# Expert stages with stationary weights, no transposes between the two products, and the slot result copied by ScalarE

## The diff under test

In up, the expert's weights become the stationary operand and the transposed rows the moving one, 128 columns of weights at a time. The hidden tile then stands in PSUM with its features on the partitions, as down reads it, and the stage hid (transposes and the copy back) is dropped. The copy of the slot's result from PSUM moves from VectorE to ScalarE. The semaphore slot_y is split into slot_w (weights, product) and slot_y (result). The tables get new times: among other things the row transposes are sorted earlier. The diff, without the lines of the event table and without blank lines:

```diff
         ("scatter", 0, dict(pool=86.023)), ("scatter", 1, dict(pool=107.868)), ("scatter", 2, dict(pool=117.436)),
         ("scatter", 3, dict(pool=141.747))],
     PH_M0: [
-        ("load", 0, dict(sp=0.00)), ("rows", 0, dict(pe=3.39, act=3.81)), ("weights", 0, dict(dve=2.84)),
-        ("up", 0, dict(pe=4.83, act=5.91)), ("hid", 0, dict(pe=6.73, act=6.94)),
-        ("down", 0, dict(pe=8.29, dve=9.64)), ("store", 0, dict(sp=10.34))],
+        ("load", 0, dict(sp=0.000)), ("rows", 0, dict(pe=2.000, act=3.330)), ("up", 0, dict(pe=4.134, act=5.733)),
+        ("weights", 0, dict(dve=4.159)), ("down", 0, dict(pe=5.768, act=7.704)), ("store", 0, dict(sp=8.004))],
     PH_Q: [
         ("load", 0, dict(sp=0.000, pool=2.000)), ("combine", 0, dict(dve=2.359)), ("store", 0, dict(sp=3.360)),
         ("stats", 0, dict(dve=3.700, pool=10.576)), ("rows", 0, dict(pe=7.994, act=3.787)),
...
         ("store", 0, dict(sp=85.083)), ("places", 0, dict(dve=117.578)), ("scatter", 0, dict(pool=127.320)),
         ("scatter", 1, dict(pool=127.660)), ("scatter", 2, dict(pool=140.442)), ("scatter", 3, dict(pool=140.753))],
     PH_M1: [
-        ("load", 0, dict(sp=0.00)), ("rows", 0, dict(pe=6.95, act=8.19)), ("weights", 0, dict(dve=6.15)),
-        ("up", 0, dict(pe=8.93, act=10.55, dve=10.70)), ("hid", 0, dict(pe=14.19, act=15.86)),
-        ("down", 0, dict(pe=19.23, dve=20.49)), ("store", 0, dict(sp=21.19))],
+        ("load", 0, dict(sp=0.000)), ("rows", 0, dict(pe=2.000, act=3.417)), ("weights", 0, dict(dve=4.684)),
+        ("up", 0, dict(pe=5.476, act=7.101, dve=12.530)), ("down", 0, dict(pe=10.827, act=12.130)),
+        ("store", 0, dict(sp=12.430))],
     PH_O: [
         ("load", 0, dict(sp=0.00, pool=0.00)), ("combine", 0, dict(dve=5.86)), ("store", 0, dict(sp=6.56))],
 }
 ROUTING = ("collect", "choose", "ranks", "ranked", "places", "scatter")
-BEAT = {PH_A: 17.500, PH_M0: 2.176, PH_Q: 3.800, PH_B: 8.300, PH_C: 14.000, PH_M1: 3.724, PH_O: 2.200}
+BEAT = {PH_A: 17.500, PH_M0: 1.600, PH_Q: 3.800, PH_B: 8.300, PH_C: 14.000, PH_M1: 2.900, PH_O: 2.200}
 def timetable(phase, engine):
...
                             sp.wait_ge(S["slot_ps"][t], counter(phase, r - 1)("slot_ps", 0, "rows"))
                         sp.dma_start(h[:, t], rows_at(m["rows"], first)).then_inc(S["slot_in"][t], 16)
                     if name == "store":
-                        sp.wait_ge(S["slot_y"][t], at("slot_y", 0, "y"))
+                        sp.wait_ge(S["slot_y"][t], at("slot_y"))
                         sp.dma_start(rows_at(m["out"], r * (G * P) + t * P), o[:, t]).then_inc(S["slot_out"][t], 16)
                 run(sp, "sp", phase, stage)
...
                         act.wait_ge(S["slot_ps"][t], at("slot_ps", 0, "up"))
                         nc.scalar.activation(big[:, t, 0:m["F"]], lo(t)[:, 0:m["F"]],
                                              ACT.Gelu if phase == PH_M0 else ACT.Silu).then_inc(S["slot_act"][t], 1)
-                    if name == "hid":
-                        act.wait_ge(S["slot_ps"][t], at("slot_ps", 0, "hid"))
-                        nc.scalar.activation(big[:, t, 1024:1024 + m["F"]], lo(t)[:, 0:m["F"]], ACT.Copy)\
-                            .then_inc(S["slot_act"][t], 1)
+                    if name == "down":
+                        if not (isinstance(r, int) and r == 0):
+                            act.wait_ge(S["slot_out"][t], counter(phase, r - 1)("slot_out"))
+                        act.wait_ge(S["slot_ps"][t], at("slot_ps", 0, "y"))
+                        nc.scalar.activation(o[:, t], hi(t)[:, 0:C], ACT.Copy).then_inc(S["slot_y"][t], 1)
                 run(act, "act", phase, stage)
...
                         pe.wait_ge(S["slot_in"][t], at("slot_in"))
                         if not (isinstance(r, int) and r == 0):
-                            pe.wait_ge(S["slot_y"][t], counter(phase, r - 1)("slot_y", 0, "y"))
+                            pe.wait_ge(S["slot_y"][t], counter(phase, r - 1)("slot_y"))
                         nc.tensor.transpose(hi(t)[:, 0:P], h[:, t], ident[:, :]).then_inc(S["slot_ps"][t], 1)
                     if name == "up":
-                        pe.wait_ge(S["slot_y"][t], at("slot_y", 0, "weights"))
+                        pe.wait_ge(S["slot_w"][t], at("slot_w", 0, "weights"))
                         pe.wait_ge(S["slot_act"][t], at("slot_act", 0, "rows"))
-                        for i in range(up // min(up, 512)):
-                            n = min(up, 512)
-                            last = nc.tensor.matmul(bank[2 * t + i][:, 0:n], hT[:, t],
-                                                    expert_w[:, t, i * n:(i + 1) * n], start=True, stop=True)
+                        for i in range(up // P):
+                            last = nc.tensor.matmul(bank[2 * t + i // 4][:, i % 4 * P:(i % 4 + 1) * P],
+                                                    expert_w[:, t, i * P:(i + 1) * P], hT[:, t], start=True, stop=True)
                         last.then_inc(S["slot_ps"][t], 1)
-                    if name == "hid":
+                    if name == "down":
                         if phase == PH_M1:
-                            pe.wait_ge(S["slot_y"][t], at("slot_y", 0, "hid"))
+                            pe.wait_ge(S["slot_w"][t], at("slot_w", 0, "hid"))
                         else:
                             pe.wait_ge(S["slot_act"][t], at("slot_act", 0, "act"))
                         for i in range(F // P):
-                            last = nc.tensor.transpose(lo(t)[:, i * P:(i + 1) * P], big[:, t, i * P:(i + 1) * P],
-                                                       ident[:, :])
-                        last.then_inc(S["slot_ps"][t], 1)
-                    if name == "down":
-                        pe.wait_ge(S["slot_act"][t], at("slot_act", 0, "hid"))
-                        for i in range(F // P):
-                            last = nc.tensor.matmul(hi(t)[:, 0:C], big[:, t, 1024 + i * P:1024 + (i + 1) * P],
+                            last = nc.tensor.matmul(hi(t)[:, 0:C], big[:, t, i * P:(i + 1) * P],
                                                     expert_w[:, t, up + i * P:up + (i + 1) * P],
                                                     start=(i == 0), stop=(i == F // P - 1))
                         last.then_inc(S["slot_ps"][t], 1)
...
                             v.wait_ge(S["slot_ps"][t], counter(phase, r - 1)("slot_ps", 0, "y"))
                         nc.vector.tensor_copy(expert_w[:, t, 0:up], m["w1"][:, bass.ds(e * up, up)])
                         nc.vector.tensor_copy(expert_w[:, t, up:up + F], m["w2"][:, bass.ds(e * F, F)])\
-                            .then_inc(S["slot_y"][t], 1)
+                            .then_inc(S["slot_w"][t], 1)
                     if name == "up" and phase == PH_M1:
                         v.wait_ge(S["slot_act"][t], at("slot_act", 0, "act"))
                         nc.vector.tensor_tensor(big[:, t, 0:F1], hi(t)[:, :], big[:, t, 0:F1], ALU.mult)\
-                            .then_inc(S["slot_y"][t], 1)
-                    if name == "down":
-                        if not (isinstance(r, int) and r == 0):
-
-                            v.wait_ge(S["slot_out"][t], counter(phase, r - 1)("slot_out"))
-                        v.wait_ge(S["slot_ps"][t], at("slot_ps", 0, "y"))
-                        nc.vector.tensor_copy(o[:, t], hi(t)[:, 0:C]).then_inc(S["slot_y"][t], 1)
-
+                            .then_inc(S["slot_w"][t], 1)
                 run(v, "dve", phase, stage)
             def quantise(at, event, i, t, src, dst, col):
```

More of the change, by code:

```diff
@@ L94 @@
     "logits": {PH_A: seq(1), PH_Q: seq(1), PH_C: seq(1)},
-    "slot_ps": {PH_M0: seq(1, "rows", "up", "hid", "y"), PH_M1: seq(1, "rows", "up", "hid", "y")},
-    "slot_act": {PH_M0: seq(1, "rows", "act", "hid"), PH_M1: seq(1, "rows", "act", "hid")},
-    "slot_y": {PH_M0: seq(1, "weights", "y"), PH_M1: seq(1, "weights", "hid", "y")},
+    "slot_ps": {PH_M0: seq(1, "rows", "up", "y"), PH_M1: seq(1, "rows", "up", "y")},
+    "slot_act": {PH_M0: seq(1, "rows", "act"), PH_M1: seq(1, "rows", "act")},
+    "slot_w": {PH_M0: seq(1, "weights"), PH_M1: seq(1, "weights", "hid")},
+    "slot_y": {PH_M0: seq(1), PH_M1: seq(1)},
     "loaded": {PH_A: seq(2), PH_Q: seq(1), PH_C: seq(2), PH_O: seq(1)},
```

## The computation

```
# layer 0: E=8 experts, the best K=2 of them for each row, F=256
h = gelu(einsum('nc,ecf->enf', xf, w1e))      # 128 -> 256
y_all = einsum('enf,efc->nec', h, w2e)        # 256 -> 128
...
# layer 1: E=4 experts, the best one for each row, Dff=512
gv = h @ expert_wv[e]                         # 128 -> 1024
gate_raw, value = split(gv, 2, axis=-1)
y = gate_raw * sigmoid(gate_raw) * value @ expert_proj[e]   # 512 -> 128
```

## Where the time went without the edit

| what | value |
|---|---|
| median of 3 runs | 2088.28 us (2054.11 to 2102.36) |
| profiled execution, its time and its span | 2077.91 us, 2076.1 us |
| PE busy | 1621.4 us (78%) |
| DVE busy | 1381.5 us (67%) |
| ACT busy | 945.0 us (46%) |
| POOL busy | 946.5 us (46%) |
| chain that ended last, shares | PE 54%, POOL 15%, issue 11%, DVE 8% |
| 800 to 820 us (in PH_M0) | PE busy 15.72 of 20.00 us, granted clock 1.00 |
| 1890 to 2004 us (in PH_M1) | PE busy 111.24 of 114.00 us, granted clock 0.96 |

### Its profile

One profiled execution on the slowest core, in us unless ns is written; L12 is line 12 of the kernel. 1 busy time (PEld: TensorE's weight loads), 2 busy tenths in 40 slices (PEclk: granted clock), 3 DMA queues, 4 the chain that ended last, 5 costly groups with the idle time before them and its releaser, 6 DMA issues.

```text
span 2076.1 us, 47099 instructions
## 1 busy us (share of the span) xinstructions
PE 1621.4 (78%) x15534; PEld 1145.4 (55%) x15534; DVE 1381.5 (67%) x3920; ACT 945.0 (46%) x2410; POOL 946.5 (46%) x1823
## 2 busy tenths in 40 slices
PE   4998988988889937766636888858889888875970
PEld 2666666666666625545534666636666565553650
DVE  2585767757677643336677999957777888854641
ACT  2464545645555415541134777624444444432430
POOL 4454645647556440018842444414454556531017
PEclk9996878869788658995555555558876989866995
DMA  4000000000000002222200000000000000001113
GB/s 153 6 13 15 17 15 18 17 12 21 17 19 14 13 24 62 70 65 67 66 21 1 1 0 0 1 16 15 13 17 20 16 20 20 10 11 36 41 49 103
DMA packets 92770, 57.79 MB, mean 28 GB/s; under 512 B 15456, under 2 KB 89056, under 8 KB 92128
## 3 DMA queue, kind: packets, MB, share of 16 engines
q1 hardware_dynamic: 86496, 43.32, 7.2%
q0 software_dynamic: 6144, 12.60, 2.0%
HBM read 33.19 MB, written 22.68 MB: 27 GB/s over the span
## 4 chain that ended last, share of the span: by engine, by line
PE 54%; POOL 15%; issue 11%; DVE 8%; ACT 4%; SPq 4%; DMA 2%; DVEq 0%; POOLq 0%; ACTq 0%
PE bank L987 11%; PE bank L1011 10%; PE bank L1001 9%; POOL big L682 4%; PE bank L936 4%; PE bank L1080 3%; POOL rstd L602 3%; PE bank L1020 2%; PE bank L929 2%; PE bank L959 2%; POOL h L608 2%; PE bank L1095 2%; POOL unused_pool L592 2%; PE bank L1145 2%; PE bank L960 2%
## 5 line engine op out<-in xcount | busy, mean ns | idle before, releaser
L1001 PE MATMUL bank<-ident,big 128*128 128x128 f32 x1408 | 273.5, 337 | 27.6 <-ACT big L800 25.1
L599 POOL TENSOR_TENSOR veps<-mv,eps 128x1 f32<-128x1 f32 (+1 forms) x256 | 49.4, 193 | 509.1 <-DVE mv L1199 501.2
L1011 PEld LDWEIGHTS bank<-vb,big 128*64 128x64 f32 x5632 | 237.9, 174 | 77.8 <-issue 45.2
L1011 PE MATMUL bank<-vb,big 128*64 128x18 f32 (+1 forms) x5632 | 259.1, 240 | 23.8 <-ACT big L809 12.5
L1231 DVE TENSOR_REDUCE rmax<-bank 128x8 f32<-128x512 f32 (+1 forms) x320 | 202.2, 632 | 107.9 <-PE bank L987 106.0
L809 ACT ACTIVATE big<-bank 128x512 f32<-128x512 f32 (+1 forms) x384 | 208.7, 558 | 118.8 <-PE bank L1001 115.6
L987 PE MATMUL bank<-kown,qk 32*64 32x256 f32 (+1 forms) x2560 | 236.3, 445 | 26.2 <-DVE kown L1215 7.4
L800 ACT ACTIVATE big<-big 128x512 f32<-128x512 f32 (+1 forms) x384 | 224.7, 590 | 46.9 <-DVE big L1233 42.0
L1001 PEld LDWEIGHTS bank<-ident,big 128*128 128x128 f32 x1408 | 205.6, 175 | 56.7 <-ACT big L800 40.3
L1233 DVE TENSOR_TENSOR big<-bank,rmax 128x512 f32<-128x512 f32 (+1 forms) x320 | 204.2, 638 | 11.0
L592 POOL TENSOR_TENSOR unused_pool<-eps 128x1 f32<-128x1 f32 x412 | 81.3, 197 | 195.9 <-DMA scratch_out<-o 133.3
(11 more groups left out here) (268 smaller groups left out, 3572.1 us busy)
## 6 DMA issues: line engine op xcount, KB each, us to landing
h<-scratch_rows SPq DMA_DIRECT2D x108, 64.0 KB, 1.7
scratch_out<-o SPq DMA_DIRECT2D x108, 64.0 KB, 1.6
scratch_mid<-xres SPq DMA_DIRECT2D x96, 64.0 KB, 1.6
xin<-scratch_mid SPq DMA_DIRECT2D x96, 64.0 KB, 1.8
ctxin<-in_ctx SPq DMA_DIRECT2D x64, 64.0 KB, 1.9
w_f_w<-in_f_w SPq DMA_DIRECT2D x3, 1024.0 KB, 7.0
xin<-in_x SPq DMA_DIRECT2D x32, 64.0 KB, 1.8
w_f_wv<-in_f_wv SPq DMA_DIRECT2D x1, 2048.0 KB, 7.6
```

Of the source, the lines that this page charges most:

```text
L1001: last = nc.tensor.transpose(bank[2 * t + n][:, c * P:(c + 1) * P], P_(t)[:, j * P:(j + 1) * P], ident[:, :])
L1011: last = nc.tensor.matmul(lo(t)[64 * b:64 * b + 64, j * W:(j + 1) * W], PT(t)[:, j * P + 64 * b:j * P + 64 * b + 64], vb[:, b, j], start=T ...
```

## Measured

Faster: a run takes 1.5% less time than it did.

| what | before | after |
|---|---|---|
| median of 20 runs, us | 2073.51 (2044.43 to 2102.36) | 2047.79 (2014.15 to 2077.83) |
| ratio, undisturbed runs alone | 1 | 0.9848, 95% interval 0.9808 to 0.9888 |
| span of the profiled execution, us | 2076.1 | 2053.8 |

The kernel became 1.5% faster, 1.1 to 1.9%. Of 2073.51 us that is 32 us, with 23 to 40 us as the interval; the medians of all 20 runs differ by 25.7 us. An undisturbed run is one within 1.5% of the fastest of the same kernel; the others are left out of the ratio.

What follows compares the result with a forecast made beforehand. The prediction took the sync queue to bound the first expert stage and TensorE the second. 13.7 us from 36 second-stage slots and some 3 us from the drains made about 17 us, 0.8%: 2070 us, range 2040 to 2097.

Steps and rivals of the forecast that it cites:

- TensorE paces the second stage: Second expert stage: TensorE's chain sets the pace, 3.16 us a slot before and 2.78 us after, 13.7 us over 36 slots.
- up in 16 passes of 128 columns: Second expert stage, TensorE: up as 16 passes at 0.111 us each was to cost 1.78 us.
- the way to 2120 us: Second stage's up: sixteen weight loads not hidden, 0.19 us a pass, 32 us more over 36 slots; no separate chance given.
- dropping the transposes by itself: Second expert stage, TensorE: without hidden transposes the chain was to be 2.78 us, 0.38 us less a slot.
- VectorE stays below TensorE's cycle: Second expert stage: VectorE, with two weight copies and the product, was to stay below TensorE's new chain of 2.78 us.
- the first stage gains nothing in the steady state: First expert stage: the sync queue paces it at 7.65 us for four loads, its instructions unchanged, so no steady gain.
- The drains: End of each expert stage: one hidden transpose and its copy fewer, together some 3 us by estimate.
- the sum: Both expert stages: the predicted savings together, about 17 us, 0.8%.

## Review

### Why the prediction was right or wrong

The main cause: in the second expert stage (PH_M1) TensorE's cycle for a slot of 128 rows fell from 3.16 to 2.79 us, and that stage gave 17.4 of the 24.6 us by which the two stages became shorter. The cycle fell because the hidden transposes went (those of the hidden tile between up and down) and because, at the same time, the rows for up were ready when TensorE came to it. The other 7.2 us came from the first stage (PH_M0): the loop of instructions on its sync queue took 7.39 us for four slots instead of 7.65, and the queue got ahead sooner at the start.

Forecast were 17 us, 0.8%; measured was 1.5% (1.1 to 1.9%). The 2070 us themselves lie 22 us above the measured 2047.79, and 15 of these come from the starting point: the forecast started from 2088.28 us, the median of three runs, and the median of twenty is 2073.51 us. That the time lies in the range says little for the mechanism, since the range was mostly the spread of the times before.

- TensorE paces the second stage, and up in 16 passes of 128 columns costs 1.78 us: right. Up took 1.79 us and the cycle 2.79 us, where 2.78 was forecast, and the slots gave some 13 us where 13.7 were forecast; no pass cost 0.19 us, so the way to 2120 us (up not hiding its weight loads) did not come about.
- That dropping the transposes by itself would give 0.38 us a slot: the result was right, its ground was not complete. With the rows transposed one slot later, as in the order before, and the transposes still gone, a slot took 3.12 us: 0.04 us was left of 0.37. ScalarE then runs a 0.60 us activation ahead of the 0.45 us copy of the rows, and up waits for the copy. With TensorE's order left so and ScalarE's copy put ahead of the activation, the slot took 2.79 us again: this shows the cause. The prediction counted TensorE's instructions and did not ask when up's input would be there; before, the 0.44 us of hidden transposes stood ahead of the row transpose and gave the activation that much of a start, and up waited for the copied rows (hT) at its first three slots only, 2.2 us in all. The Trainium skill says, in "PSUM — Partial Sum Buffer", section "Engine vs sequencer instructions", that ScalarE's queue is strictly first in, first out; the trace with the rows one slot later agrees: the copy started 0.49 us behind the activation, though its rows were there 0.4 us earlier.
- That VectorE stays below TensorE's cycle: right with its copy of the result moved to ScalarE. With that copy back on VectorE, between a product and the next weights, a slot took 3.86 us; no run shows whether another order on VectorE would do without the move.
- That the first stage gains nothing in the steady state, since "the diff leaves the queue's instructions as they are": this step failed. The queue does pace the stage, and the work taken from the other engines gave nothing in the steady state, as forecast: with all of it gone and the stores sorted as before, the stage took 152.6 us against 153.4, and four loads 7.60 us. But the split semaphore and the later stores changed the loop that the queue runs. With these alone in the kernel before, four loads took 7.37 instead of 7.65 us and the stage 147.0 us, 4.0 us less in the loop and 2.4 us less at its start. A table of times and a count on a semaphore are code on the queue that sets the pace.
- The drains, 3 us for both stages by estimate: 1.3 us at the end of the second stage and 0.5 us at the end of the first (6.58 to 6.09 us from the last load to the next phase's).
- Left out of the sum: the start of the second stage. Up to the fifth up it became 4.6 us shorter; four slots at 0.37 us make 1.5 us of that, which the sum has, and 3.1 us are its own. Rows transposed ahead let TensorE begin its second up without a wait of 0.91 us, and only one up (3.40 us) ran at the lower clock, where two (3.75 us each) did before. With the rows sorted one slot later, the second up waited 0.91 us again, two ups took 3.75 us each, and it was 25.7 us to the fifth up (26.3 before, 21.7 after): the order of the rows makes this start.
- Left open: the stages give 24.6 us, the undisturbed runs 32 us with 23 to 40 as the interval, the medians of all runs 25.7 us. What lies between is within what the unchanged rest of the span does from run to run (1762 to 1794 us), and no run shows that the change moves it.

### What to carry to other kernels

Work taken out of a bounding engine becomes time only if the inputs of what follows are ready that much earlier: look for the producer's place in its own engine's order, and move it ahead in the same edit. Where a queue's instruction loop is the pace, list its instructions with the pauses between them: here the same number of instructions took 7.60 or 7.39 us by where the stores stood, and taking work off the other engines gave nothing in the steady loop. When unchanged phases move by more than the effect, cut the stage out of each trace and compare its length.

### What was not expected of the hardware

The sync queue's loop took the same instructions, but for one, in 7.65 or 7.39 us for four slots, and the pauses between instructions made the difference (2.09 against 1.80 us); the one behind the taken branch was 0.226 or 0.123 us. The count of instructions doesn't decide it: a loop of as many instructions as the faster one had 2.10 us of pauses, with 0.226 us behind the branch. A register load of slot_i took 258 ns on this queue, the median of 108 before and of 108 after. The Trainium skill gives about 200 ns a register, in "Runtime: NRT & Kernel Launch", section "Instruction fetch mechanics", where it tells of registers loaded from HBM; slot_i is a tile in SBUF, and the measured figure is the one that counts in this loop, four times in each turn.
